# Router logits as extra columns, second norm per expert tile, smaller routing groups and W1 tiles by DMA in an attention and expert kernel

## What was changed

The centred router weights become 8 extra columns of the kv product and, multiplied by the projection weights, 8 extra columns of the projection product. The logits are summed from the two, up to each token's own scale, which the choice of experts doesn't need. ScalarE copies the projection product to SBUF, and x1 is computed from there. x1's mean, rstd and gate are no longer computed per batch: the row carries x1, the difference of the two best logits and the token number, and the second pass computes statistics for each expert tile, rstd and gate for groups of up to three tiles, the gate with tanh. The routing groups are of 4, 4, 2, 2, 2, 1 and 1 batches in place of eight pairs. The epsilon add moves from VectorE to GpSimd. W1 tiles are loaded from DRAM by DMA into four buffers in place of VectorE's copy, row tiles go into 39 buffers with up to 12 loads ahead, and the table has one tile per partition. Loops are unrolled, and the preparation of the weights is reordered.

```diff
+    UT = 12
+    W1_SLOTS = 4
...
+    K_, B_, V_, KVW = 0, D, D + E, 2 * D + E
+
+    O_, A_, G_, PJW = 0, D, D + E, 2 * D + E
+
+    BQ, BKV, BPJ, BIASW = 0, D, D + KVW, D + KVW + PJW
...
+    GROUPS = [(0, 4), (4, 8), (8, 10), (10, 12), (12, 14), (14, 15), (15, 16)]
+    PT = TB * max(hi - lo for lo, hi in GROUPS)
+    GROUP_OF_LAST = {hi - 1: n for n, (lo, hi) in enumerate(GROUPS)}
...
+        TRIPLES = [(0, 1), (1, 2), (2, 3)] + [(t, min(t + 3, NT)) for t in range(3, NT, 3)]
...
+        SCATTERS = {s: [] for s in range(NB + LAG + 3)}
+        for n_, (lo_, hi_) in enumerate(GROUPS):
+            for i_, b_ in enumerate(range(lo_, hi_)):
+                SCATTERS[hi_ + 6 + i_].append((n_, b_))
...
+            def load_w1(t):
+                expert = sp.value_load(tile_expert[t:t + 1, 0:1], min_val=0, max_val=E - 1)
+                if t >= W1_SLOTS:
+                    sp.wait_ge(S["hid_in_ps"], t - W1_SLOTS + 1)
+                sp.dma_start(w1_tile[:, t % W1_SLOTS, :], w1[:, bass.ds(expert * HID, HID)])\
+                  .then_inc(w1_in[t % W1_SLOTS], 16)
+
+            def load_rows(t):
+                row = sp.value_load(tile_row[t:t + 1, 0:1], min_val=0, max_val=E * REGION - P)
+                if t >= UT:
+                    sp.wait_ge(S["got_n_done"], t - UT + 1)
+                sp.dma_start(got[:, t, :], rows_dram[bass.ds(row, P), :]).then_inc(got_in[t % UT], 16)
+
+            load_w1(0)
+            load_w1(1)
+            sp.wait_ge(S["padding_in"], 16)
+            sp.wait_ge(S["scattered"], 16 * NB * TB)
 
             def step(at):
-                t = at(0)
-                if t is not None:
-                    row = sp.value_load(tile_row[0:1, bass.ds(t.n, 1)], min_val=0, max_val=E * REGION - P)
-                    if t.least >= UT:
-
-                        sp.wait_ge(S["done_ready"], t.n - UT + 1)
-                    sp.dma_start(got[:, t.slot(UT), :], rows_dram[bass.ds(row, P), :])\
-                      .then_inc(got_in[t.slot(UT)], 16)
-            pass_2(sp, step)
-
-            for h in range(UT):
-                sp.wait_ge(out_done[h], 16 * ((NT - 1 - h) // UT + 1))
+                t0, t4 = at(0), at(4)
+                if t0 is not None:
+                    load_rows(t0)
+                if t4 is not None and t4 >= 2:
+                    load_w1(t4)
...
+                    g.tensor_scalar_add(var_eps[:, s, lo:hi, :], moments[:, s, lo:hi, :, 1], LN_EPS)\
+                     .then_inc(S["eps_added"], 1)
+                    pool.wait_ge(S["eps_added"], s)
+                    g.tensor_tensor(rstd[:, s, lo:hi, :], var_eps[:, s, lo:hi, :], neg_half[:, lo:hi, :], ALU.pow)\
+                     .then_inc(S["rstd_done"], 1)
...
+                for n, b in SCATTERS[s]:
+                    if b == GROUPS[n][0]:
+                        pool.wait_ge(S["pos_done"], n + 1)
+                        pool.wait_ge(S["diff_done"], n + 1)
+                        pool.sem_inc(S["passed_gate"], 1)
+                    for t in range(TB):
+                        scatter(b, t)
...
+                if t0 in TRIPLE_OF_LAST:
+                    n = TRIPLE_OF_LAST[t0]
+                    lo, hi = TRIPLES[n]
+                    pool.wait_ge(S["moments3_done"], hi)
+                    g.tensor_scalar_add(var_eps3[:, lo:hi], moments3[:, lo:hi, 1], LN_EPS).then_inc(S["eps3_added"], 1)
+                    pool.wait_ge(S["eps3_added"], n + 1)
+                    g.tensor_tensor(rstd3[:, lo:hi], var_eps3[:, lo:hi],
+                                    neg_half[:, :, :].rearrange("p k t -> p (k t)")[:, 0:hi - lo], ALU.pow)\
+                     .then_inc(S["rstd3_done"], 1)
...
+                        t_.matmul(kv_ps[t][:, 0:KVW], ones_b[:, 0:P], bias3[:, BKV:BKV + KVW],
+                                  start=True, stop=False)
+                        mm = t_.matmul(kv_ps[t][:, 0:KVW], xnT[:, h, P * t:P * t + P], wkv[:, 0:KVW],
                                        start=False, stop=True)
...
-                        mm = t_.transpose(x1T_ps[:, P * t:P * t + P], rows[:, b5.slot(UB), t, 0:D], ident[:, :])
-                    mm.then_inc(S["x1T_in_ps"], 1)
...
+                        t_.matmul(proj_ps[t][:, 0:PJW], ones_b[:, 0:P], bias3[:, BPJ:BPJ + PJW],
...
+                        mm = t_.matmul(proj_ps[t][:, 0:PJW], attnT[:, h, P * t:P * t + P], wpj[:, :],
...
-                        mm = t_.matmul(logit_ps[:, TB * h + t, :], x1T[:, h, P * t:P * t + P], wr_c[:, :],
-                                       start=True, stop=True)
-                    mm.then_inc(S["logits_in_ps"], 1)
...
+                        i = a.activation(squares[:, h, t, :], proj_ps[t][:, O_:O_ + D], ACT.Square,
+                                         scale=D ** -0.5, accum_out=moments[:, b6 + 6, 1, t, 1:2])
+                    i.then_inc(S["moments2_done"], 1)
+                    if b6 >= 4:
+                        act.wait_ge(S["x1_done"], b6 - 3)
+                        gone = [m for m, (lo, hi) in enumerate(GROUPS) if lo <= b6 - 4]
+                        act.wait_ge(S["logit_a_done"], len(gone))
+                    for t in range(TB):
...
+                        i = a.copy(proj[:, b6 % 4, t, :], proj_ps[t][:, A_:PJW])
+                    i.then_inc(S["proj_done"], 1)
...
-                    a.activation(exp_gap[:, :], gap[:, :], ACT.Exp).then_inc(S["exp_gap_done"], 1)
...
+                    a.activation(tanh_gap[:, lo:hi], gap[:, lo:hi], ACT.Tanh, scale=0.5)\
+                     .then_inc(S["tanh_done"], 1)
...
+                    v.tensor_tensor(by_batch[0], proj[:, lo % 4:lo % 4 + hi - lo, :, 0:E],
+                                    rstd[:, lo + 6:hi + 6, 1, :].unsqueeze(3).to_broadcast([P, hi - lo, TB, E]),
+                                    ALU.mult).then_inc(S["logit_a_done"], 1)
...
+                    v.tensor_tensor(by_batch[1], by_batch[0], logit_b[:, lo:hi, :, :], ALU.add)\
+                     .then_inc(S["logits_done"], 1)
...
+                        i = v.scalar_tensor_tensor(rows[:, b6, t, 0:D], proj[:, b6 % 4, t, E:E + D],
+                                                   rstd[:, s, 1, t:t + 1], resid[:, b6 % 8, t, :],
                                                    ALU.mult, ALU.add)
...
+                        i = v.scalar_tensor_tensor(logit_b[:, b3, t, :], v_sb[:, b3 % 2, t, 0:E],
+                                                   grow1[:, b3, t:t + 1], router_beta[:, :], ALU.mult, ALU.add)
+                    i.then_inc(S["logit_b_done"], 1)
...
-                    aggregate(3, b5, lambda t: moments[:, (u + 1) % 2, 2, t, :], stat3)
...
-            link(v.tensor_tensor(over[:, :, :], n_tok[:, :].unsqueeze(2).to_broadcast([P, E, TOK // P]),
...
+            link(v.scalar_tensor_tensor(tiles_f[:, :], count_ps, 1.0 / P, tiles_const[:, :],
+                                        ALU.mult, ALU.subtract))
+            link(v.tensor_scalar(tiles_f[:, :], tiles_f[:, :], 0.5 - 0.5 / P, WHOLE, ALU.add, ALU.add))
+            link(v.tensor_scalar_add(n_tiles[:, :], tiles_f[:, :], -WHOLE))
...
+            v.tensor_scalar(reached[:, 1:E + 1], tiles_upto[:, :], tile_no[:, 0:1], None, ALU.is_le)
...
-                v.tensor_copy(w1_tile[:, t.slot(2), :], w1_sb[:, bass.ds(expert * HID, HID)])\
-                 .then_inc(S["w1_tile_done"], 1)
...
+                t0, t1, t2, t3, t6 = at(0), at(1), at(2), at(3), at(6)
+                if t0 is not None:
+                    dve.wait_ge(got_in[t0 % UT], 16 * (t0 // UT + 1))
+                    v.bn_stats(stat3[:, t0 % 2, :], got[:, t0, 0:D]).then_inc(S["stats3_done"], 1)
+                if t1 in TRIPLE_OF_LAST:
+                    n = TRIPLE_OF_LAST[t1]
+                    lo, hi = TRIPLES[n]
+                    dve.wait_ge(S["rstd3_done"], n + 1)
+                    v.tensor_tensor(gap[:, lo:hi], got[:, lo:hi, DIFF], rstd3[:, lo:hi], ALU.mult)\
+                     .then_inc(S["gap_done"], 1)
+                if t0 is not None:
+                    dve.wait_ge(S["stats3_done"], t0 + 1)
+                    dve.sem_inc(S["passed_gate"], 1)
+                    v.bn_aggr(moments3[:, t0, :], stat3[:, t0 % 2, :]).then_inc(S["moments3_done"], 1)
+                if t3 is not None:
+                    h = t3 % 2
+                    dve.wait_ge(S["rstd3_done"], TRIPLE_OF[t3] + 1)
+                    if t3 >= 2:
+                        dve.wait_ge(S["got_in_ps"], t3 - 1)
+                    v.tensor_scalar(got_n[:, h, :], got[:, t3, 0:D], moments3[:, t3, 0:1], rstd3[:, t3:t3 + 1],
+                                    ALU.subtract, ALU.mult).then_inc(S["got_n_done"], 1)
+                if t2 in TRIPLE_OF_LAST:
+                    n = TRIPLE_OF_LAST[t2]
+                    lo, hi = TRIPLES[n]
+                    dve.wait_ge(S["tanh_done"], n + 1)
+                    v.tensor_scalar(gate[:, lo:hi], tanh_gap[:, lo:hi], -0.5, 0.5, ALU.mult, ALU.add)\
+                     .then_inc(S["gate_done"], 1)
```

(69 more changed lines are left out.)

935 lines of the change are left out of this document (433 added, 502 removed).

## What the kernel has to compute

```python
def ref(x, W_qkv, b_qkv, W_proj, b_proj, gamma, beta, Wr, W1, W2):
    H = layernorm(x)                                  # [16, 256, 128]
    q, k, v = heads(H @ W_qkv.T + b_qkv)              # 16 heads of 8
    q, k = elu(q) + 1, elu(k) + 1
    kv, k1 = einsum('bhnd,bhnv->bhdv', k, v), k.sum(axis=2)
    out = einsum('bhnd,bhdv->bhnv', q, kv) / clip((q * k1).sum(-1), 1e-6)
    out = out.reshape(16, 256, 128) @ W_proj.T + b_proj
    x1 = x + layernorm(out) * gamma + beta + H
    flat = layernorm(x1).reshape(4096, 128)
    top_vals, top_idx = top_k(flat @ Wr, 2)           # 8 experts
    gate, e = softmax(top_vals)[:, 0], top_idx[:, 0]
    y = gelu(flat @ W1[e]) @ W2[e]                    # 128 -> 512 -> 128
    return x1 + gate[:, None] * y.reshape(x1.shape)
```

## Where the time went without the edit

| what | value |
|---|---|
| median of 3 runs | 219.66 us (218.51 to 220.61) |
| span of the profiled execution | 217.1 us |
| TensorE busy | 179.9 us (83%) |
| VectorE busy | 146.2 us (67%) |
| GpSimd busy | 119.3 us (55%) |
| ScalarE busy | 103.6 us (48%) |
| DMA, mean over the span | 67 GB/s |

### Profiler output for the unedited kernel

How to read it: one execution, slowest core, us unless ns; L and a number is a source line. 1 busy time by engine, 2 the same in 40 slices (tenths; PEclk the granted TensorE clock), 3 DMA queues, 4 the chain that set the end, 5 groups by cost and what they waited for, 6 DMA issues and landing times.

```text
span 217.1 us, 5165 instructions
## 1 busy us (share of the span) xinstructions
PE 179.9 (83%) x1264; PEld 150.0 (69%) x1266; DVE 146.2 (67%) x653; ACT 103.6 (48%) x312; POOL 119.3 (55%) x170
## 2 busy tenths in 40 slices
PE   6575999998999979895670549999999999999930
PEld 2353787776867767684530239999989999999920
DVE  3889789999999999897647514555545555555410
ACT  2355787777777767662210025443434444444310
POOL 4453574387877778787667501544535445545550
PEclk9889999999999999999675588999999999999985
DMA  4999100000000000000101121222222222212000
GB/s 115 361 425 414 43 5 0 2 29 25 25 26 25 25 12 25 28 26 25 37 14 40 50 49 38 74 64 60 70 61 54 65 65 62 73 55 67 27 2 0
DMA packets 9759, 14.47 MB, mean 67 GB/s; under 512 B 2233, under 2 KB 7995, under 8 KB 9358
## 3 DMA queue, kind: packets, MB, share of 16 engines
q1 hardware_dynamic: 6912, 9.20, 13.0%
q0 software_dynamic: 2464, 4.81, 6.6%
q10 hardware_dynamic: 366, 0.26, 0.4%
HBM read 9.46 MB, written 5.26 MB: 68 GB/s over the span
## 4 chain that ended last, share of the span: by engine, by line
PE 48%; DVE 19%; issue 10%; POOL 8%; DMA 6%; ACT 2%; SPq 1%; POOLq 1%; DVEq 1%
PE bank L598 16%; PE bank L609 16%; POOL moments L408 4%; PE bank L551 3%; POOL expert_rows L379 3%; PE bank L591 3%; DMA expert_rows<-rows,pos 3%; DMA x_sb<-x 2%; PE bank L487 2%; DVE stat L753 2%; DVE attn L800 2%; DVE rows L861 2%; PE bank L504 2%; DVE regrouped L812 2%; DVE gate_den L918 1%
## 5 line engine op out<-in xcount | busy, mean ns | idle before, releaser
L441 POOL DMA_INDIRECT out<-done,done_token x39 | 38.5, 988 | 49.1 <-DVE done L1002 46.7
L609 PE MATMUL bank<-w_sb,hid 128*128 x312 | 42.8, 280 | 0.0
L598 PE MATMUL bank<-got_T,w_tile 128*128 128x128 f32 x312 | 42.6, 281 | 0.0
L379 POOL DMA_INDIRECT expert_rows<-rows,pos x32 | 32.7, 1022 | 15.3 <-issue 10.8
L598 PEld LDWEIGHTS bank<-got_T,w_tile 128*128 128x128 f32 x312 | 39.1, 197 | 0.2
L609 PEld LDWEIGHTS bank<-w_sb,hid 128*128 128x128 f32 x312 | 37.9, 191 | 1.0 <-issue 0.2
L408 POOL TENSOR_TENSOR moments<-moments,neg_half 128x6 f32<-128x6 f32 (+2 forms) x21 | 23.8, 1131 | 25.4 <-DVE moments L794 25.3
L675 ACT ACTIVATE hid<-bank 128x512 f32<-128x512 f32 x39 | 23.3, 598 | 24.9 <-PE bank L598 24.8
L976 DVE COPY w_tile<-w_sb 128x512 f32 x39 | 16.7, 428 | 20.2 <-issue 12.4
L679 ACT COPY got_T<-bank 128x128 f32<-128x128 f32 x39 | 10.3, 265 | 30.8 <-PE bank L591 30.8
L487 PE MATMUL bank<-wqkv,xnT 128*128 128x256 f32 x64 | 19.2, 396 | 0.0
(11 more groups left out here) (138 smaller groups left out, 355.9 us busy)
## 6 DMA issues: line engine op xcount, KB each, us to landing
w_sb<-w SPq DMA_DIRECT2D x2, 2048.0 KB, 17.4
got<-expert_rows SPq DMA_DIRECT2D x39, 66.0 KB, 1.8
x_sb<-x SPq DMA_DIRECT2D x1, 1536.0 KB, 9.5
out<-done,done_token POOLq DMA_INDIRECT x39, 2.3
expert_rows<-pad_rows POOLq DMA_DIRECT2D x4, 132.0 KB, 6.7
expert_rows<-rows,pos POOLq DMA_INDIRECT x32, 2.4
x_sb<-x SPq DMA_DIRECT2D x2, 128.0 KB, 4.5
x_sb<-x SPq DMA_DIRECT2D x1, 256.0 KB, 6.0
```

The costliest lines, as they stand in the source:

```text
L379: g.indirect_dma_start(out=rows_dram, in_=rows[:, (b.c - (not last)) % UB, tile, :], out_offset=bass.IndirectOffsetOnAxis(ap=pos[:, (b.c / ...
L441: g.indirect_dma_start(out=out, out_offset=bass.IndirectOffsetOnAxis(ap=done_token[:, t.slot(UT):t.slot(UT) + 1], axis=0), in_=done[:, t.s ...
L598: mm = t_.matmul(hid_ps[h][:, c, :], w1_tile[:, h, P * c:P * c + P], got_T[:, h, :], start=True, stop=True)
L609: mm = t_.matmul(y_ps[h], hid[:, h, c, :], w2_sb[:, bass.ds(expert * HID + P * c, P)], start=c == 0, stop=c == CH - 1)
```

## Timing with the edit

The edit cost 8.5% of the run time.

| what | before | after |
|---|---|---|
| median | 219.08 us (218.24 to 220.61) | 237.44 us (235.79 to 239.65) |
| ratio after to before | | 1.0846, 95% interval 1.0758 to 1.0935 |
| span of the profiled execution | 217.1 us | 236.6 us |
| start to the first projection product | 23.2 us | 30.0 us |
| first to last projection product | 82.9 us | 88.6 us |

The change makes the kernel 8.5% slower. The medians are of all executions; the ratios leave out those in a slower state, with a lower granted clock, that some of them show. The five stretches of the profiled executions add up to the two spans, and show where the 19.5 us between them lie: 6.8 in the start, 5.7 in the attention stage, 7.8 in the expert stage.

A forecast was written before the change was run, and what follows sets the result against it. GpSimd was to become the attention stage's limit; in the expert stage TensorE was busy 79.4 of 85 us, its products unchanged. Terms -4 + 2 - 3 - 2 = -7 us gave 212.5 us, range 204 to 219.

The forecast's parts named there:

- Weights by DMA have room, since the DMA share is 0.21.: Expert stage: loading weights by DMA was taken to fit, as the DMA share before was 0.21; no time charged.
- the early rows: Expert stage: rows loaded twelve tiles ahead may give back 3 us of TensorE's 5.6 us idle.
- The strongest way to the other side: Expert stage: one DMA queue, two register loads per tile, 0.2 us more for each of 39 tiles, 222 us; slower 0.13.
- GpSimd becomes the limit of the attention stage: Attention stage: 32 scatters 43.5 us, powers with adds some 17, residual adds 6; 67 us in all.
- About 1 us less per batch on VectorE and TensorE.: Attention stage: work taken out of each batch saves 1 us on VectorE and nearly 1 us on TensorE.
- The last scatter 4 us earlier.: End of attention stage: last scatter some 4 us earlier; two scatters follow the last positions, the 2.36 us landing wait stays.
- Routing of the last batch 2 us shorter: Between the stages: shorter routing of the last batch, with a last group of one batch, saves another 2 us.
- first expert tile 2 us longer: Start of expert stage: the first expert tile also waits for statistics and a power, about 2 us more.

## Afterwards

### Why the prediction was wrong

The kernel became 8.5% slower (219.1 to 237.4 us) where 212.5 us were forecast. The largest cause that is shown: in the expert stage SyncE issues both the rows and W1 of each tile, each behind a read of a register, 1.1 us apiece and 2.2 us a tile, and TensorE needs only 1.9 (its busy time per tile where it never waits). With W1 issued by ScalarE, same bytes and same buffers, the kernel took 225.1 us, 12.3 less, 9.8 of them within the stage. The second cause that is shown: the closing of the routing groups (the step in which a group's experts are chosen and its places counted) stalls TensorE in the attention stage. With the counts of every group and the choice of experts of the first four each one step later it took 226.4 us, 11.1 less, 10.5 of them within the stage.

- **"Weights by DMA have room, since the DMA share is 0.21."** This step failed first. The share says how full the 16 DMA engines are; it says nothing of the engine that issues. Before, SyncE issued one load per tile, behind one register read, and had time left. Twice that at 1.1 us is more than TensorE's 1.9 us. The 3 us that the early rows were to give back became a loss of 7.8 us. Once SyncE had only the rows to load, with W1 moved to ScalarE, the stage took 74.0 us, 2.0 less than before the change; how much of this the early rows give wasn't run by itself.
- **The strongest way to the other side.** It named this very mechanism and its size, 0.2 us per tile: (83.8 - 76.0) / 39 = 0.20 us. It was given too little weight, though the chain of the kernel before already held its price: its first two row loads, each behind a register read, were issued at 125.47 and 126.59 us, 1.1 us apart. Its 222 us holds nothing else that lost: 39 times 0.2 us on top of the forecast 212.5 us is 220.3, and 223.3 without the 3 us of the early rows. So it missed the closes and the start.
- **GpSimd becomes the limit of the attention stage, with 67 us of work between the first scatter and the last.** Not in this kernel as a whole: the stretch took 75.6 us, and 15.2 of them are five waits, the longest 4.1 us. In parts of the stretch, some 39 us together, it did work without a wait longer than 0.31 us; in the first of them it took 4.6 us from power to power, where a step of TensorE took 4.4. With the counts and the choice later the same stretch took 60.4 us with 2.7 us of such waits, and VectorE waited for GpSimd. So the engine was named rightly, its work was less than the 67 us, and the closes, which the forecast left out, stood in front of it.
- **About 1 us less per batch on VectorE and TensorE.** Right for ten of fifteen steps, 4.4 us in place of 5.5. The five steps in which a group closes weren't costed at all. They took 6.2 to 11.0 us. In the first of them VectorE waits 1.15 us for a power of the same step (a power is GpSimd's reciprocal standard deviation), does some fourteen operations of the choice in between those of the batches, TensorE waits for the choice and the positions, and its granted clock falls to 0.50 for the next 5.5 us. The size of the group alone isn't it: the third close, of two batches as in the kernel before, took 9.5 us. Counts one step later alone gave 5.6 us; with the choice of the first four groups later too, their closes fell to 5.7 to 6.6 us, the granted clock read 1.00 over 30 to 85 us in place of 0.88, and the stage took 78.1 us, 4.8 less than before the change. So the relief was real, and the closes, as they were ordered, took it back.
- **The last scatter 4 us earlier.** It was issued 6.9 us later (122.05 to 128.95): the start was 6.8 us and the attention stage 5.7 us longer. Four scatters followed the last positions, not two, and the last took 3.52 us to land, where 2.36 were to stay.
- **The start.** No term stood for it, and it cost 6.8 us. VectorE's preparation of the weights stands in one block ahead of a small operation that ScalarE waits 4.3 us for. But with that operation first, or the preparation spread over three steps, the first projection came only 1.3 and 1.5 us earlier, and kernels with the same start differ by 2.2. Nearly all of the delay is there at the first kv product (16.4 us in place of 10.0); but with the preparation spread that product came at 13.1 and the first projection still at 28.4. Why the start is longer stays open.
- **Routing of the last batch 2 us shorter, first expert tile 2 us longer.** Right in direction. From the last projection to the issue of the first rows it was 14.7 us in place of 19.4, so the gain was 4.7. From there to the first transpose of rows it took 6.7 us in place of 3.4, so the price was 3.3.

Within their stages the two causes come to 9.8 + 10.5 = 20.3 us, against 18.4 us between the medians. They are more than what these two stages lost (7.8 + 5.7 us), since either stage ends up shorter than before the change; the 6.8 us of the start stay open. Whether they add up wasn't run. W1 by ScalarE, the counts one step later and the preparation behind the operation that ScalarE waits for gave 220.65 us together, where the single gains of 22.0 us would have made 215.4.

### What to carry to other kernels

When loads move to DMA, price them on the engine that issues them, register reads and all, against the time per tile of the engine that they feed; a low share of the DMA engines is no room if one queue does the issuing. Cost the steps that carry extra work, as the closes of the groups here, by themselves: an in-order engine that waits there for another one's result of the same step delays everything behind it, and an average over the stage hides that. A result that is wanted some steps later anyway can be taken from a step before, so that nobody waits for it. And the added-up work of an engine tells what limits a stage only where the waits around that engine are small.

### What the runs showed of the hardware

- A load whose address comes from a table in SBUF cost SyncE 1.1 us from issue to issue: 0.33 us for the issue, the rest the register read and address steps. The read itself (TENSOR_LOAD; ns, least, median and most) is 0.27 us, and 0.15 us of register operations behind it end 0.45 us after it began:

```profile
L273 SPq TENSOR_LOAD <-tile_row x39: 267/275/358, 132.5 to 211.6; - x39
```

  The Trainium skill ("DMA: Bandwidth & Descriptors", section "Latency and other measured facts") puts the floor of a `tensor_load` at about 600 ns; the trace shows the read at less than half of that, and the cost of read, address and issue together at nearly twice that figure. Here the measurement decides.
- In the inner part of the expert stage the same loads went at 196 GB/s with two issuing engines and 174 with one, the DMA share 0.66 and 0.60. With one, SyncE waited 0.5 us for a buffer in the whole stage; with two, 14.0.
- A stall of TensorE was paid twice. In the first closing step of the changed kernel it waited 1.81 and 0.98 us within 4.5 us, and then ran 5.5 us at a granted clock of 0.50, the 1.2 GHz level, with kv products of 1.09 us in place of 0.61. In the first closing step of the kernel with counts and choice later it waited 1.12 us, and the clock stayed at 1.00.
